# A transformer layer with ternary FFN weights on eight cores: K built by rows of E, another VectorE order in attention, 17 w1 blocks ahead, LayerNorm statistics moved

### What is the reference?

```python
def attn(x, Wq, bq, Wk, bk, Wv, bv):      # x (4, 2048, 2048), 16 heads, 4 groups, d = 128
    q = einsum('bse,hed->bhsd', x, Wq) + bq
    k = repeat(einsum('bse,ged->bgsd', x, Wk) + bk, 4)
    v = repeat(einsum('bse,ged->bgsd', x, Wv) + bv, 4)
    p = softmax(causal(einsum('bhqd,bhkd->bhqk', q, k) / sqrt(128)))
    return einsum('bhqk,bhkd->bhqd', p, v)

def ffn(x, w1, w3, w2):                   # hidden 5461
    tq = lambda w: clip(round(w / s), -1, 1) * s      # s = mean(abs(w)) of the whole matrix
    g = silu(x @ tq(w1).T) * (x @ tq(w3).T)
    return g @ tq(w2).T

x = layernorm(x + attn(x, ...))
x = layernorm(x + ffn(x, w1, w3, w2))
```

### Which lines change?

1. K and V: WK becomes one tensor in the order of E. WK, X2 and X3 are loaded together by rows of E, and K of both chunks is summed into all eight banks as the rows land; then V of both chunks, by quarters of WV, then chunks 0 and 1 as before. SyncE's stream of w1 starts after X0 and not X3. The copies of V scaled for the other core's rows come after all of V.
2. Attention: A times V of a head's step 2 goes behind the Q matmuls; VectorE evacuates Q ahead of the masks in steps 5 and 9 (the masks of steps 4 and 8 wait for them), and has 4 or 3 background pieces a head instead of 5 or 4.
3. FFN, first half: NF is 17 and not 14. 42 passes and not 48 lie in the stream ahead of the first w1 block, and the numbers by block are others.
4. FFN, second half: the statistics (bn_stats) of column groups 0 to 2 come after all eight evacuations and the quantizing; in group 3 each tile is normalized and stored right after its own evacuation, the last tile in four pieces, two on each engine.

```diff
--- before.py
+++ after.py
@@ -16,7 +16,7 @@
 NW2 = 44
 CSM = float(np.float32(1.0 / np.sqrt(128.0)))
 WCNT = float(np.float32(0.5 / (HID * EE)))
-NF = 14
+NF = 17
 LAG = 2
 NEG = -3.0e38
 IN_LO, IN_HI = 2.0 ** -60, 2.0 ** 60
@@ -124,7 +124,7 @@
     d_xT = nc.dram_tensor("xT", [4, 128, 8192], F32, kind="ExternalInput").ap()
     d_xq = nc.dram_tensor("xq", [8, 128, EE], F32, kind="ExternalInput").ap()
     d_wq = nc.dram_tensor("wq_sb", [HH, 128, 2048], F32, kind="ExternalInput").ap()
-    d_wk = nc.dram_tensor("wk_sb", [GG, 128, 2048], F32, kind="ExternalInput").ap()
+    d_wk = nc.dram_tensor("wk_sb", [128, 8192], F32, kind="ExternalInput").ap()
     d_wv = nc.dram_tensor("wv_sb", [128, 8192], F32, kind="ExternalInput").ap()
     d_w1 = nc.dram_tensor("w1_sb", [NHC, 128, 2048], F32, kind="ExternalInput").ap()
     d_w3 = nc.dram_tensor("w3_sb", [NHC, 128, 2048], F32, kind="ExternalInput").ap()
@@ -142,7 +142,7 @@
     X = [at("X%d" % c, (R0, R0 + 16384, R1, R1 + 16384)[c], 8192, BF16) for c in range(4)]
-    WK = [at("WK%d" % g, R1 + 32768 + g * 4096, 2048, BF16) for g in range(GG)]
+    WK = at("WK", R1 + 32768, 8192, BF16)
     WV = at("WV", R1 + 49152, 8192, BF16)
     XR = [at("XR%d" % s, R1 + s * 8192, 2048, F32) for s in range(8)]
     KT = [at("KT%d" % g, R2 + g * 4096, 2048, BF16) for g in range(GG)]
@@ -214,23 +214,23 @@
         t_cf = dma("sp", CFT[:], d_cf, "cf")
         t_cb = dma("sp", CB[:], d_cb, "cb")
         t_bv = dma("sp", BV[:], d_bv, "bv")
-        CHUNKS = (2, 3, 0, 1)
-        t_wk, t_wv, t_x = [None] * GG, [None] * 2, [[None] * 4 for _ in range(4)]
-
-        def load_x(c):
+
+
+        ROWS = [(0, 1), (1, 2)] + [(r, r + 2) for r in range(2, NEC, 2)]
+        t_xk, t_wv, t_x = [None] * NEC, [None] * 4, [[None] * 4 for _ in range(2)]
+        for n, (r0, r1) in enumerate(ROWS):
+            cols = slice(r0 * 512, r1 * 512)
+            for dst, src in ((WK, d_wk), (X[2], d_xT[2]), (X[3], d_xT[3])):
+                t = dma("pool", dst[:, cols], src[:, cols], "xk%d" % n)
+            for r in range(r0, r1):
+                t_xk[r] = t
+        for qu in range(4):
+            t_wv[qu] = dma("pool", WV[:, qu * 2048:(qu + 1) * 2048],
+                           d_wv[:, qu * 2048:(qu + 1) * 2048], "wv%d" % qu)
+        for c in range(2):
             for qu in range(4):
                 t_x[c][qu] = dma("pool", X[c][:, qu * 2048:(qu + 1) * 2048],
                                  d_xT[c][:, qu * 2048:(qu + 1) * 2048], "x%d%d" % (c, qu))
-
-        t_wk[0] = dma("pool", WK[0][:], d_wk[0], "wk0")
-        load_x(CHUNKS[0])
-        for g in range(1, GG):
-            t_wk[g] = dma("pool", WK[g][:], d_wk[g], "wk%d" % g)
-        for hf in range(2):
-            t_wv[hf] = dma("pool", WV[:, hf * 4096:(hf + 1) * 4096],
-                           d_wv[:, hf * 4096:(hf + 1) * 4096], "wv%d" % hf)
-        for c in CHUNKS[1:]:
-            load_x(c)
         t_wq = [None] * HH
         q_done = [None] * HH
@@ -258,10 +258,10 @@
               + [(w, i) for i in range(NF, NHC) for w in ("w1", "w3")])
         NWT = len(WT)
         PRE = 8
-        EARLY = [4, 3, 5]
-        LATE = [4, 2, 2, 2, 1, 1, 1, 0, 0, 0, 5]
-        spq = [("a", j) for j in range(PRE + 48)]
-        ja = PRE + 48
+        EARLY = [3, 2, 6]
+        LATE = [4, 2, 2, 2, 2, 2, 2, 2, 1, 1, 0, 0, 0, 5]
+        spq = [("a", j) for j in range(PRE + 42)]
+        ja = PRE + 42
         for k in range(NF):
             spq.append(("w", k))
             n = (EARLY + LATE)[k]
@@ -284,7 +284,7 @@
                 sp_at[0] += 1
                 w, r = ab_tile[i] if kind == "a" else WT[i]
                 t = dma("sp", ST[s][:], (d_w1 if w == "w1" else d_w3)[r], "st%d" % s,
-                        slot_free[s] + (t_x[3] if kind == "a" and i == 0 else []))
+                        slot_free[s] + (t_x[0] if kind == "a" and i == 0 else []))
                 slot_free[s] = None
                 if kind == "a":
                     t_ab[i], ab_slot[i] = t, s
@@ -341,62 +341,72 @@
         bfree = [[] for _ in range(8)]
+        t_kend, t_vend = [None] * 4, [None] * 4
+
+        def k_mm(b, c, g, ec):
+            return put("pe", lambda e: e.matmul(
+                bank(b), WK[:, ec * 512 + g * 128:ec * 512 + (g + 1) * 128],
+                X[c][:, ec * 512:(ec + 1) * 512], start=(ec == 0), stop=(ec == NEC - 1)),
+                (bfree[b] if ec == 0 else []) + [t_xk[ec] if c > 1 else t_x[c][ec // 4]],
+                sig=(ec == NEC - 1))
+
+        def k_out(b, c, g, t):
+            t_kend[c] = t
+            t = put("dve", lambda e: e.tensor_scalar(
+                KT[g][:, c * 512:(c + 1) * 512], bank(b), CFT[:, C_BK + g:C_BK + g + 1], CSM,
+                ALU.add, ALU.mult), [t, t_cf])
+            bfree[b] = [t]
+
+        def v_mm(b, c, tt, ec):
+            return put("pe", lambda e: e.matmul(
+                bank(b), X[c][:, ec * 512 + tt * 128:ec * 512 + (tt + 1) * 128],
+                WV[:, ec * 512:(ec + 1) * 512], start=(ec == 0), stop=(ec == NEC - 1)),
+                (bfree[b] if ec == 0 else []) + [t_wv[ec // 4]], sig=(ec == NEC - 1))
+
+        def v_out(b, c, tt, t):
+            t_vend[c] = t
+            kb = c * 4 + tt
+            t = put("dve", lambda e: e.tensor_tensor(
+                vt4[:, kb * 4:kb * 4 + 4, 0:128],
+                bank(b).rearrange("p (g d) -> p g d", g=4),
+                BV[:].rearrange("p (g d) -> p g d", g=4), ALU.add), [t, t_bv])
+            bfree[b] = [t]
+            return t
+
+
+        CG = [(c, g) for c in (2, 3) for g in range(GG)]
+        for ec in range(NEC - 4):
+            for g in range(GG):
+                for c in (2, 3):
+                    k_mm(CG.index((c, g)), c, g, ec)
+        for b, (c, g) in enumerate(CG):
+            for ec in range(NEC - 4, NEC):
+                t = k_mm(b, c, g, ec)
+            k_out(b, c, g, t)
+        t_o = [None] * 8
+        for qu in range(4):
+            for b, (c, tt) in enumerate(CG):
+                for ec in range(qu * 4, qu * 4 + 4):
+                    t = v_mm(b, c, tt, ec)
+                if qu == 3:
+                    t_o[b] = v_out(b, c, tt, t)
+        for b in range(8):
+            put("dve", lambda e, b=b: e.tensor_scalar(
+                vo4[:, b * 4:b * 4 + 4, 0:129], vt4[:, (8 + b) * 4:(9 + b) * 4, 0:129],
+                CFT[:, C_OTH + b:C_OTH + b + 1], None, ALU.mult), [t_o[b], t_ones])
+
         u = 0
-        kv_done = []
-        t_kend, t_vend = [None] * 4, [None] * 4
-        for c in CHUNKS:
+        for c in range(2):
             for g in range(GG):
-                b = u % 8
+                for ec in range(NEC):
+                    t = k_mm(u % 8, c, g, ec)
+                k_out(u % 8, c, g, t)
                 u += 1
-                p.wait("pe", bfree[b] + [t_wk[g]])
+            for tt in range(4):
                 for ec in range(NEC):
-                    t = put("pe", lambda e, b=b, g=g, c=c, ec=ec: e.matmul(
-                        bank(b), WK[g][:, ec * 128:(ec + 1) * 128], X[c][:, ec * 512:(ec + 1) * 512],
-                        start=(ec == 0), stop=(ec == NEC - 1)),
-                        [t_x[c][ec // 4]], sig=(ec == NEC - 1))
-                t_kend[c] = t
-                t = put("dve", lambda e, b=b, g=g, c=c: e.tensor_scalar(
-                    KT[g][:, c * 512:(c + 1) * 512], bank(b), CFT[:, C_BK + g:C_BK + g + 1], CSM,
-                    ALU.add, ALU.mult), [t, t_cf])
-                bfree[b] = [t]
-            bs = [(u + tt) % 8 for tt in range(4)]
-            u += 4
-            t_pv = [None] * 4
-
-            def v_mm(tt, ecs):
-                b = bs[tt]
-                for ec in ecs:
-                    t_pv[tt] = put("pe", lambda e, b=b, c=c, tt=tt, ec=ec: e.matmul(
-                        bank(b), X[c][:, ec * 512 + tt * 128:ec * 512 + (tt + 1) * 128],
-                        WV[:, ec * 512:(ec + 1) * 512],
-                        start=(ec == 0), stop=(ec == NEC - 1)),
-                        (bfree[b] if ec == 0 else []) + [t_wv[ec // 8]], sig=(ec == NEC - 1))
-
-            def v_out(tt):
-                kb = c * 4 + tt
-                t = put("dve", lambda e, b=bs[tt], kb=kb: e.tensor_tensor(
-                    vt4[:, kb * 4:kb * 4 + 4, 0:128],
-                    bank(b).rearrange("p (g d) -> p g d", g=4),
-                    BV[:].rearrange("p (g d) -> p g d", g=4), ALU.add), [t_pv[tt], t_bv])
-                bfree[bs[tt]] = [t]
-                if kb >= 8:
-                    t = put("dve", lambda e, kb=kb: e.tensor_scalar(
-                        vo4[:, (kb - 8) * 4:(kb - 7) * 4, 0:129], vt4[:, kb * 4:kb * 4 + 4, 0:129],
-                        CFT[:, C_OTH + kb - 8:C_OTH + kb - 7], None, ALU.mult), [t, t_ones])
-                return t
-
-            if c == CHUNKS[0]:
-
-                for tt in range(4):
-                    v_mm(tt, range(8))
-                for tt in range(4):
-                    v_mm(tt, range(8, NEC))
```

(89 more changed lines are left out.)

### Where does the old version spend its time?

The page is one execution under the profiler, slowest core; times in us unless marked ns, Lnnn a source line. Parts: engine busy times, 40 slices in busy tenths (PEclk is TensorE's granted clock), DMA queues, the critical chain, the costliest instruction groups (busy, mean ns, idle before and its releaser), DMA issues.

```text
span 1352.9 us, 18654 instructions; the slowest of 8 cores (1347.6 to 1352.9 us)
## 1 busy us (share of the span) xinstructions
PE 1272.3 (94%) x6824; PEld 615.9 (46%) x6824; DVE 849.3 (63%) x1215; ACT 443.1 (33%) x545; POOL 80.0 (6%) x150
## 2 busy tenths in 40 slices
PE   4999999998987999999999999999999999999996
PEld 1444455555554444444444444444444444444442
DVE  0222477776787364877676766667795397675853
ACT  0031477776778556320223232321010400000014
POOL 4000000000001000100000000000001000000000
PEclk9999999999999999999999999999999999999998
DMA  9999999999979897995767777774452855444416
GB/s 151 178 253 290 305 282 287 292 268 272 288 273 340 260 346 280 323 340 181 282 229 265 293 252 270 248 265 179 164 195 90 306 187 179 154 145 138 148 54 250
DMA packets 47474, 321.52 MB, mean 238 GB/s; under 512 B 5264, under 2 KB 5520, under 8 KB 11536
## 3 DMA queue, kind: packets, MB, share of 16 engines
q1 hardware_dynamic: 26352, 188.12, 41.2%
q0 software_dynamic: 21024, 132.13, 32.2%
HBM read 324.42 MB, written 16.78 MB: 252 GB/s over the span
## 4 chain that ended last, share of the span: by engine, by line
PE 78%; DVE 8%; DMA 6%; issue 4%; ACT 2%; POOL 1%; DVEq 0%; SPq 0%; ACTq 0%; POOLq 0%
PE ps L894 41%; PE ps L1091 21%; PE ps L413 5%; DMA X<-xT 4%; PE ps L369 3%; PE ps L353 3%; PE ps L473 2%; DMA ST<-w_sb 2%; ACT PT L487 2%; PE ps L514 2%; DVE XR L536 2%; DVE PT L496 1%; DVE QT L423 1%; DVE BNS L547 1%; DVE ACC L319 1%
## 5 line engine op out<-in xcount | busy, mean ns | idle before, releaser
L894 PE MATMUL ps<-XT,QNL 128*128 128x512 bf16 x2144 | 463.1, 379 | 0.0
L894 PEld LDWEIGHTS ps<-XT,QNL 128*128 128x128 bf16 x2144 | 209.8, 98 | 252.7
L1091 PE MATMUL ps<-W2Q,G 128*128 128x512 bf16 x1376 | 298.4, 379 | 5.6 <-DVE X L1098 4.7
L1091 PEld LDWEIGHTS ps<-W2Q,G 128*128 128x128 bf16 x1376 | 134.3, 98 | 169.6 <-issue 8.8
L487 ACT ACTIVATE PT<-ps 128x768 bf16<-128x768 f32 (+3 forms) x176 | 148.7, 867 | 102.9 <-PE ps L473 100.1
L588 DVE SCALAR_TENSOR_TENSOR QNL<-ST,SM,QNL 128x1024 bf16<-128x1024 f32 x134 | 172.1, 1285 | 14.3 <-DVE QNL L586 0.5
L907 ACT ACTIVATE SIL<-ps,SM 128x512 f32<-128x512 f32 x58 | 39.8, 687 | 333.7 <-PE ps L894 333.7
L413 PE MATMUL ps<-X,WQ 128*128 128x512 bf16 x512 | 131.1, 381 | 5.0 <-DVE QT L423 4.2
L588 DVE SCALAR_TENSOR_TENSOR W2Q<-W2F,SM,W2Q 128x1024 bf16<-128x1024 f32 x88 | 110.9, 1260 | 9.2
L917 DVE SCALAR_TENSOR_TENSOR G<-ps,SM,SIL 128x512 bf16<-128x512 f32 x58 | 43.1, 749 | 110.1 <-PE ps L894 110.1
L316 ACT ACTIVATE ST<-ST 128x1024 f32<-128x1024 f32 (+1 forms) x71 | 92.8, 1308 | 55.3 <-DMA ST<-w_sb 55.2
(11 more groups left out here) (72 smaller groups left out, 807.6 us busy)
## 6 DMA issues: line engine op xcount, KB each, us to landing
ST<-w_sb SPq DMA_DIRECT2D x167, 1024.0 KB, 8.7
W2F<-w_sb POOLq DMA_DIRECT2D x80, 1024.0 KB, 7.2
X<-xT POOLq DMA_DIRECT2D x16, 512.0 KB, 50.9
WQ<-wq_sb POOLq DMA_DIRECT2D x16, 512.0 KB, 12.1
XR<-xq POOLq DMA_DIRECT2D x8, 1024.0 KB, 33.4
x1spill<-XR POOLq DMA_DIRECT2D x8, 1024.0 KB, 14.9
out<-X SPq DMA_DIRECT2D x7, 1024.0 KB, 3.9
W2F<-w_sb POOLq DMA_DIRECT2D x8, 768.0 KB, 6.0
```

The costliest lines, as they stand in the source:

```text
L894: t = put("pe", lambda e, ec=ec: e.matmul(bank(b), qn(k)[:, ec * 128:(ec + 1) * 128], XT[:, ec * 1024 + hf * 512:ec * 1024 + (hf + 1) * 51 ...
L1091: return put("pe", lambda e: e.matmul(bank(t), G[hc][:, t * 128:(t + 1) * 128], W2Q[j % 5][:, hl * 512:(hl + 1) * 512], start=(hc == 0), s ...
```

### How fast was the old version?

| | |
|---|---|
| time, median of 3 | 1358.9 us (1357.72 to 1359.15) |
| the profiled execution's own time / its span | 1354.55 / 1352.9 us |
| TensorE busy | 1272.3 us (94%) |
| VectorE busy | 849.3 us (63%) |
| ScalarE busy | 443.1 us (33%) |
| spans of the cores | 1347.6 to 1352.9 us |
| mean granted clock of TensorE, all cores | 0.991 to 0.993 |

### Faster or slower?

The kernel now needs 1.1% less time.

| | before | changed |
|---|---|---|
| time, median of 4 | 1359.03 us (1357.72 to 1362.2) | 1343.8 us (1343.06 to 1344.56) |
| ratio | | 0.9887, 95% interval 0.9875 to 0.9898 |
| profiled execution's own time / its span | 1354.55 / 1352.9 us | 1344.1 / 1342.4 us |
| TensorE busy | 1272.3 us (94%) | 1272.7 us (95%) |
| VectorE busy | 849.3 us (63%) | 831.7 us (62%) |

A forecast was written before the change was run, and what follows sets the result against it. TensorE was taken to bound the kernel, busy 1272.3 of 1352.9 us. Terms of 5.5 (first stage) + 12 (attention) + 3 (second half) + 2.5 (end) - 1 (w1 loads) = 22 us gave 1337 us, range 1326 to 1349.

The forecast's parts named there:

- 12 of the 27 us of listed waits: Attention: fewer background pieces and masks behind the Q evacuation win 12 of about 27 us of TensorE's short waits.
- a lead from the LayerNorm stretch and five slots: FFN's w1 stage: this lead should cover most of 124 us of loads against 117 of matmuls; 1 us lost.
- 5.5 were to be gained: K and V stage: K needs only twelve pieces, 414 matmuls follow, Q starts at 135 us; gain 5.5 us.
- the forecast arrival: K and V stage: the last of the twelve 1 MB pieces lands at about 46 us.
- 5.5 were forecast: FFN's second half: 3 us from shorter waits for bank evacuation, 2.5 us at the end.
- ScalarE's last pass was to be halved: End of the kernel: ScalarE's 1.22 us is halved, with smaller last stores and tile 6 leaving earlier; 2.5 us together.
- The rival of the prediction: Attention gains nothing, w1 starves on loads for 15 to 20 us, about 1364 us; chance of slower 0.06.
- four terms: Whole kernel: first stage 5.5 us gained, attention 12, second half with end 3 + 2.5, w1 stage 1 lost.

### Why the prediction held in its total and not in its terms

**What made the kernel faster** is, first, attention: it lasted 250.3 us instead of 277.3. Its matmuls are the same, but TensorE sat idle in it for 8.3 us instead of 28.6. The prediction named the mechanism, short VectorE jobs in the wrong order and too many of them, and counted on 12 of the 27 us of listed waits. The step that failed is this size, half the waits taken as untouchable without a reason: 20.3 us of idle time went, and another 4.8 us of the matmuls' busy time. The term was undersized by 15 us. Two parts of the change act here. With the new order of masks and Q evacuation alone, attention took 267.6 us, and A times V still waited 15.2 us for VectorE; with one background piece a head fewer alone it took 263.5, and the scores and the Q matmuls still waited some 10 us for it.

Net of what the next stage gave back, only the order counts: alone it made the kernel 8.3 us faster (ratio 0.9939, 0.9915 to 0.9963), while fewer pieces in attention, with the passes moved behind it, made it 2.0 us slower (1.0015, 1.0004 to 1.0025). The order and the second half of the FFN (8.5 us alone) are what the kernel won.

**The w1 stage gave more than half of it back.** The prediction set 39 loads at 331 GB/s, 124 us, against 117 us of matmuls, and said that a lead from the LayerNorm stretch and five slots would cover most of the difference: 1 us lost. w1 and w3 took 15.2 us more, 10.0 of them TensorE's waits for quantized blocks (14.3 us, and 4.3 before). With seven loads and passes left out of that stage it was back at 606.1 us (606.7 before the change), and the kernel 12.5 us faster; the waits of ScalarE and VectorE say that it was the loads which held it. The failed step is the lead. The DMA engines had nothing free to build one: from 399 to 525 us their mean busy share was 1.00, LayerNorm stretch and w1 stage together. The sum also left out the eight stores of the residual that run there; at 1.05 MB and 327 GB/s they are an estimated 26 us of the same queue, and the chain of waits shows 33.36 us for one of them to land. They ran in the kernel before too, which had some room left: from 416 to 530 us the busy share was 0.91 there. An estimate from the increase alone comes closer: ten more loads (seven for passes, three for blocks) are 32 us at 331 GB/s, three more blocks of matmuls 21, so 11 us are lost. How much of the loss is due to the stores alone, no run shows.

**The first stage lost 6 us where 5.5 were to be gained.** The prediction had K of two chunks built as its rows of E land, priced the last rows by the number of 1 MB pieces ahead of them (46 us), and added the matmuls behind. The count was right: 12 pieces instead of 16, 414 matmuls after the last. The failed step was to price the arrival at the old rate. The rows land at 54.2 us and not at 46, because they come in pieces of a quarter and half the old size; on the slowest core their rate in the first 30 us was 126 GB/s where whole pieces reach 148 (126 to 141 and 147 to 153 over the eight cores). With WK, X2 and X3 loaded by four rows, in pieces of the old size, the last rows were there by 44.4 us, Q began at 134.5 us (forecast 135), and the kernel was 6.5 us faster than the change. With the old first stage put back it was 6.0 us faster, so even at the forecast arrival the new order of loads won no time over the old one that could be measured: Q began 3.1 us earlier, and attention then took 253.1 us instead of 250.5, which stays open. A second loss was not thought of at all: starved of rows, TensorE's granted clock was 0.83 from 20 to 40 us and 0.75 from 40 to 60, and 0.50, its lower level of 1.2 GHz, in the last 10 us of that. The 30 matmuls behind the last rows took 9.56 us, where at 0.216 us each they take 6.5. The rows, 8.2 us late, and these 3.1 are nearly all of the 11.4 us by which Q missed its forecast. "TensorE: Matmul & The Clock Gate" of the Trainium skill, in its section on HAM oscillation, describes such a pattern: short bursts of matmuls between waits for loads, after which the next burst starts at the lower clock. This trace agrees, with 0.83 and 0.75 against 1.00 and 0.97 in the same stretches before.

**The second half gave 9.2 us where 5.5 were forecast.** The change takes the LayerNorm statistics out of the way of the evacuations of the banks and stores the last tiles earlier and in smaller pieces. The matmuls took 298.4 us instead of 304.0: all of the 4.7 us of waits for the evacuation are gone, where 3 were counted, and the end is 3.6 us shorter instead of 2.5. Alone, this part gave 8.5 us (0.9937). The mechanism was right for the matmuls, the size low. At the end one reason was wrong: ScalarE's last pass was to be halved, but its two passes of 0.81 and 0.43 us take as long as the one of 1.22; 2.4 of the 3.6 us lie behind the last pass, where stores of 256 KB land in a median of 3.1 us instead of 5.5 for 512 KB.

**The rival of the prediction**, attention winning nothing and w1 starving for 15 to 20 us, was wrong in its first half and right in its second: w1 and w3 took 15.2 us more. So the errors of +13.7 us in the first stage, +14.2 in w1 and w3 and +1.1 in LayerNorm stood against -15 in attention and -3.7 behind it. In the profiles that leaves some 9 us, in the measured times 6.8. That the total came so near, with four terms off by 4 to 15 us, is luck.

### What carries over to other kernels?

Work taken out of a stage is free only if the stage that receives it has room on the resource it uses: here attention won 13.8 us and the w1 stage lost 14.2. Count that stage's whole DMA traffic, spills too, against its matmul time, and count no lead where the engines have no free time. Splitting loads so that compute can start sooner has a price in their rate (126 and not 148 GB/s here): change their order and keep the pieces large, and then measure whether an earlier start reaches the end of the kernel, which here it did not. Where VectorE serves TensorE in short jobs, try their order first: it cost no other stage anything and gave 8.3 us.

### What was not expected of the hardware?

- Casting loads from GpSimd's queue: 2 and 4 KB of source per partition and piece ran at 126 GB/s (written) on the slowest core in the first 30 us, 8 KB at 148, with the engines' busy share at 1.05 and 1.04 from 20 to 40 us. "DMA: Bandwidth & Descriptors" of the Trainium skill asks, under its measured bandwidths, for transfers of 1 MiB or more; this agrees in direction. Its specifications put the least transfer for line rate at 512 B, which this kind of load does not bear out: here 15% were lost on that core with pieces well above it.
- The granted clock was 0.83 and 0.75 in two stretches of the first stage in which TensorE was busy 14.62 and 12.21 of 20 us; in the kernel before it stayed at 1.00 and 0.97 with 17.30 and 17.73 us.
- A store of 1 MB landed after a median of 14.9 us in the kernel before and 24.9 us in the changed one. The move of work out of attention does it: with that alone the median was 24.5 us, with the new order alone 15.2.
